# TensorE's order in a one-core graph kernel: masks and products of two steps taken together

## The chip, the cores and the metric

The program runs on one core of one Trainium2 chip. The metric is the device time in microseconds (us) of one execution, as the median of several runs; lower is better. The engines are TensorE (PE for its matmuls, PEld for its weight loads), VectorE (DVE), ScalarE (ACT), GpSimd (POOL) and SyncE (SP); SP and ACT issue the large DMAs.

## What is computed

Inputs are `x` (8192 x 64) and a sparse weighted adjacency matrix `adj` (8192 x 8192, f32, 268 MB, with `adj[i,i]` nonzero). Cut to what matters:

```python
Ax = adj @ x
x = _layernorm(x + 1.0 - 0.1 * x - 0.01 * sum(x * Ax, axis=1))      # call it h
node_support = concat([(A > 0) @ h, (A < 0) @ h])                    # A is adj without its diagonal
edge_output  = gru_cell(node_support, h, ...)
att = softmax(where(A > 0, e_plus, NEG_INF) ...)                     # one logit per row, from sums over (A > 0)
node_output  = gru_cell(att * A @ (h @ W), h, ...)
out = _layernorm(h + d[:, None] * edge_output + d[:, None] * node_output)   # d is the diagonal
```

So `adj` enters by two products with h-like operands: as values (`A @ h`) and as a mask (`(A > 0) @ h`), besides `A @ x` and a count of the nonzero elements of each row. h is known only after `A @ x` of its rows is.

## The kernel before

**Units and steps.** A block is 512 rows of `adj` (k = 0 to 15), a window 2048 of its columns (w = 0 to 3). A block and a window make a unit of 4 MB, and a unit has four steps of 512 x 512 elements. The ring in SBUF has three regions of one unit each. There are 416 steps, numbered n.

The first sweep (steps 0 to 255, 16 blocks of 16 steps) reads the whole matrix. Its steps are of kind FIRST (160 of them: product with x, and a count of signs) where h of the window isn't known yet, and BOTH (96: product with x and h side by side, masked product with h, count) where it is: none in blocks 0 to 3, the last 4 steps of blocks 4 to 7, the last 8 of blocks 8 to 11, the last 12 of blocks 12 to 15. The second sweep (steps 256 to 415, kind SECOND) reads again the units that had only been FIRST: product with h and masked product. It takes the blocks in alternation, 16 steps and 4 steps, later 12 and 8.

**One step.** SP and ACT each load half of a unit (`load_groups`, L299). DVE turns a step in place (`turn`, L979, 128 x 2048). ACT makes its mask, or for FIRST its signs, into one of two buffers (`scan`, L575 and L572; for BOTH a second pass at L581). PE runs `products(step)` (four logical matmuls: L789 for FIRST, L782 for BOTH, L793 for SECOND) and `masked(step)` (L810 with the mask, four matmuls of 128 x 512, and L821 for the count, four matmuls on 32 columns of the array each). The L789 and L793 matmuls use 64 of the array's columns each, one of a pair writing the low and one the high half of the output; L782 and L810 use all 128.

**What holds the order.** Each engine has its own order written out by hand, as a loop over n in which the step's own work comes first and then other pieces, each at a fixed distance from a block's first step, last step or from its `chain`. Semaphores join the engines:

- `scan(n)` waits for `turn(n)` and, since there are two mask buffers, for `masked(n - 2)`;
- `masked(n)` waits for `scan(n)`, `products(n)` for `turn(n)`;
- the first `products` of a block waits for the sums of the block two before it (`add_sums` on DVE, L1056 and L1058), as they share a PSUM bank;
- a region is asked for again by ACT two steps into the next unit (L678), after that scan has been issued.

**The chain of a block of the second sweep.** When a block's steps are done, its gates, softmax and layer norm run along the following steps. `chain` is an odd n for all 16 blocks, and they follow each other by 10 steps (273, 283, 293, ... 423). By distance from it: ACT copies the low halves (`lows`, +1, L630 and L631) and h rows (+2, L621); DVE adds the sums (+5, after `turn` of that step); PE does the logits (+3, L866), turns h (+4, L828), spreads the probabilities (+7, L885), and does the gates (+8 L892, +9 L901 to L905, +10 L910 and L911) and the turn back (+15, L917). ACT makes the reset gate (`reset_gate`, +11, L656), and DVE uses it (`reset`, +14, L1112 and L1116). So at step chain+1 of one block ACT has `lows` of that block and `reset_gate` of the one before, between two scans; and on DVE `reset` (+14) of the block before stands just ahead of the `turn` and `add_sums` (+5) of this one. In the first sweep `turn_x` (L828) comes at a block's second step, `outer_sums` (L851, L854) at its fourth, and DVE's `counts` (L1002) waits for the latter with all further turns behind it.

At n, PE takes `masked` of step n - 1, then `products` of step n, then what falls due at n.

Of the kernel before, what the change touches and what calls it, by code (L numbers as in the profile page):

```python
# [731 lines left out]
def tensor_program(pe, v):  # L732
    nc, plan, ps = v["nc"], v["plan"], v["ps"]
# [22 lines left out]
    def columns(step, i):  # L756
        return ring[:, step.unit.region, :, Q * (CPS * step.m + i):Q * (CPS * step.m + i + 1)]

    def products(step):

        n, block = step.n, step.block
        bank, other = block.number % 2, 2 + block.number % 2
        pe.wait_ge(v["s_turned"], n + 1)
        if n == 0:
            pe.wait_ge(v["s_weights_kept"], 13)
        if step.opens and block.number >= 2:
            back = block.number - 2
            if back < plan.K:
                pe.wait_ge(v["s_weighed"], 2 * (back + 1))
                if back >= 4:  # L770
                    pe.wait_ge(v["s_partials_saved"], 2 * (back - 3))
            else:
                pe.wait_ge(v["s_sums"], 2 * (back - plan.K + 1))
        if step.m == 0 and step.kind != SECOND:
            pe.wait_ge(v["s_x"][step.w], 16 * G)
        if step.m == 0 and step.kind != FIRST:
            pe.wait_ge(v["s_h_ready"], step.w + 1)
        end = n == block.end
        for i in range(CPS):
            c, rhs = CPW * step.w + CPS * step.m + i, columns(step, i)  # L780
            if step.kind == BOTH and not (step.opens_masked and i == 0):
                last = mm(ps[:, bank, :], both[:, c, :], rhs, start=False, stop=end and i == CPS - 1,  # L782
                          skip_group_check=True)
            elif step.kind == BOTH:
                mm(ps[LO, bank, :], xh[:, c, 0, :], rhs, start=False, stop=False, skip_group_check=True)
                last = mm(ps[HI, bank, :], xh[:, c, 1, :], rhs, start=True, stop=False, skip_group_check=True)
            elif step.kind == FIRST:
                o = ps[LO, bank, :] if i % 2 == 0 else ps[HI, other, :]
                last = mm(o, xh[:, c, 0, :], rhs, start=step.opens and i < 2, stop=end and i >= CPS - 2,  # L789
                          skip_group_check=True)  # L790
            else:
                o = ps[LO, bank, :] if i % 2 == 0 else ps[HI, bank, :]
                last = mm(o, xh[:, c, 1, :], rhs, start=step.opens and i < 2, stop=end and i >= CPS - 2,  # L793
                          skip_group_check=True)
        last.then_inc(v["s_products"], 1)

    def masked(step):

        n, block = step.n, step.block
        end = n == block.end  # L800
        pe.wait_ge(v["s_masks"], n + 1)
        if step.kind != FIRST:
            if step.opens_masked and step.kind == BOTH and block.k >= 5:
                pe.wait_ge(v["s_partials_saved"], 2 * (block.k - 4))
            if step.m == 0:
                pe.wait_ge(v["s_h_low"], step.w + 1)
            bank = MASKED if step.kind == BOTH else 2 + block.number % 2
            for i in range(CPS):
                c = CPW * step.w + CPS * step.m + i
                last = mm(ps[:, bank, :], parts[:, c, :], v["mask"][:, n % 2, i, :],  # L810
                          start=step.opens_masked and i == 0, stop=end and i == CPS - 1, skip_group_check=True)
        if step.kind != SECOND:
            if step.opens and block.k:
                pe.wait_ge(v["s_count_kept"], block.k)
            elif step.opens:
                pe.wait_ge(v["s_ones32_made"], 1)
            for i in range(CPS):
                marks = v["signs"][n % 2][:, i, :]
                if step.kind == BOTH:
                    marks = v["mask"][:, n % 2, i, :].bitcast(BF16)[:, 1::2]  # L820
                last = mm(ps[Q * i:Q * i + Q, COUNTS, :], v["ones32"][:, :], marks, start=step.opens, stop=end,  # L821
                          skip_group_check=True, tile_position=(0, Q * i))
        last.then_inc(v["s_masked"], 1)
# [8 lines left out]
    def turn_x(block):  # L832
        pe.wait_ge(v["s_rows_x_loaded"][block.k % 2], 16 * (block.k // 2 + 1))
        if block.k:
            pe.wait_ge(v["s_x_turned_kept"], block.k)
        turn_rows(v["xn"][:, block.k % 2, :, :], TURN).then_inc(v["s_x_turned"], 1)

    def outer_sums(block):

        k, g = block.k, block.k % 4  # L840
        pe.wait_ge(v["s_count_kept"], k + 1)
        pe.wait_ge(v["s_weighed"], 2 * (k + 1))
        if k:
            pe.wait_ge(v["s_counts_read"], k)
        else:
            pe.wait_ge(v["s_pick_made"], 3 + G)
            pe.wait_ge(v["s_consts"], 1)
        if k >= 4:
            pe.wait_ge(v["s_cfactor"], k // 4)
        for a in range(4):  # L850
            mm(ps[:, SMALL, CPW + a:CPW + a + 1], v["count"][:, P * a:P * a + P], v["pick4"][:, :],  # L851
               start=True, stop=True, skip_group_check=True)
        for c in range(CPW):
            last = mm(ps[Q * g:Q * g + Q, SMALL, c:c + 1], v["weighed"][:, Q * c:Q * c + Q], v["one"][:, :],  # L854
                      start=True, stop=True, skip_group_check=True, tile_position=(0, Q * g))
        last.then_inc(v["s_outer"], 1)

    def logits(block):
        pe.wait_ge(v["s_sums"], 2 * (block.i + 1))
        if block.i:  # L860
            pe.wait_ge(v["s_tanh_z"], block.i)
        else:
            pe.wait_ge(v["s_cfactor"], plan.W)
            pe.wait_ge(v["s_counts_read"], plan.K)
        for a in range(4):
            last = mm(ps[:, GATE_HN, a:a + 1], v["sums"][LO, P * a:P * a + P], v["va"][LO, 0, 0:1],  # L866
                      start=True, stop=True, skip_group_check=True)
        last.then_inc(v["s_logits_out"], 1)

    def turn_h(block):  # L870
        pe.wait_ge(v["s_h_rows"], 4 * (block.i + 1))
        if block.i:
            pe.wait_ge(v["s_state_part"], block.i)
        else:
            pe.wait_ge(v["s_x_turned_kept"], plan.K)
        turn_rows(v["xn"][:, block.i % 2, :, :], STATE).then_inc(v["s_h_turned"], 1)
# [31 lines left out]
    def gate_z(block):  # L908
        pe.wait_ge(v["s_h_part"], block.i + 1)
        mm(ps[LO, GATE_Z, :], v["w_edge"][:, 1, :], v["sums"][:, :], start=True, stop=True, skip_group_check=True)  # L910
        mm(ps[HI, GATE_Z, :], v["w_node"][:, 1, :], v["wsum"], start=True, stop=True,  # L911
           skip_group_check=True).then_inc(v["s_gate_z"], 1)

    def turn_back(block):
        pe.wait_ge(v["s_state"], block.i + 1)
        for a in range(4):
            last = mm(ps[:, BACK, D * a:D * a + D], v["state"][:, P * a:P * a + P], v["two"][:, :],  # L917
                      start=True, stop=True, skip_group_check=True)
        last.then_inc(v["s_turned_back"], 1)

    def missed():
# [2 lines left out]
        mm(ps[0:1, 2, 0:plan.K], v["one"][:, :], v["seen_k"][:, 0, :], start=True, stop=True,  # L924
           skip_group_check=True).then_inc(v["s_missed"], 1)

    for n in range(plan.tail):
        if 1 <= n <= plan.total:
            masked(plan.steps[n - 1])
        if n < plan.total:  # L930
            products(plan.steps[n])
        if block := plan.by_first.get(n - 1):
            turn_x(block)
        if block := plan.by_end.get(n - 4):
            outer_sums(block)
        if block := plan.by_chain.get(n - 15):
            turn_back(block)
        if block := plan.by_chain.get(n - 10):
            gate_z(block)
        if block := plan.by_chain.get(n - 3):  # L940
            logits(block)
        if block := plan.by_chain.get(n - 4):
            turn_h(block)
        if block := plan.by_chain.get(n - 7):
            spread(block)
        if block := plan.by_chain.get(n - 8):
            gate_of_h(block)
        if block := plan.by_chain.get(n - 9):
            gates_r_in(block)
        if n == plan.chains[-1].chain + 11:  # L950
            missed()
# [722 lines left out]
```

## Time and profile before

| | |
|---|---|
| median of 3 runs | 1634.13 us (1629.86 to 1638.35) |
| the profiled execution's own time | 1628.44 us |
| its span in the trace | 1626.7 us |
| mean granted TensorE clock | 0.98 |
| bytes moved, mean rate | 450.46 MB, 277 GB/s |

The profiled execution is 5.7 us under the median of the three runs, and its span 1.7 us under its own time. The first 50 us are loading; the last step's product starts at 1568.14 us, and what follows is the last chains alone.

### The profile page before, as it was taken

Reading aid. Unit: us, or ns where it says so; the run is one execution under the profiler, and the core shown is the slowest. Engines: PE = TensorE matmul, PEld = TensorE weight load, DVE = VectorE, ACT = ScalarE, POOL = GpSimd, SP = SyncE. Lnnn points to the kernel's source line nnn. Section 1 sums busy time; section 2 is a strip of 40 time slices with the busy share of each in tenths; the row PEclk is TensorE's granted clock in tenths of the full one; section 3 lists DMA queues with packets and bytes.
Section 4 is the critical chain, followed back from the end, with each engine's and each line's share of the span. In section 5 each row is a group of like instructions: output and inputs, shape, how many; then the busy total and the mean of one; then the engine's idle time right before and its main releaser. Section 6 shows DMA issues by size and latency. Waiting matters only on the chain.

```text
span 1626.7 us, 18816 instructions
## 1 busy us (share of the span) xinstructions
PE 1499.4 (92%) x7182; PEld 630.2 (39%) x7182; DVE 1103.4 (68%) x802; ACT 1149.4 (71%) x1307; POOL 222.1 (14%) x301
## 2 busy tenths in 40 slices
PE   0888988999989999999999998999999999999984
PEld 0222222334334444444444443444444444444432
DVE  2487878776785665675645538887777777878742
ACT  0776767787867987878878875776676777666660
POOL 3000000000010000010000000012233242333243
PEclk9999999999999999999999999999999999999995
DMA  9999999999987988967867867988888888998800
GB/s 270 267 367 367 368 363 327 314 331 337 325 285 238 316 274 264 309 230 235 279 228 238 271 207 251 344 292 287 300 292 271 288 297 282 298 301 270 268 20 8
DMA packets 240270, 450.46 MB, mean 277 GB/s; under 512 B 24496, under 2 KB 24512, under 8 KB 240176
## 3 DMA queue, kind: packets, MB, share of 16 engines
q1 hardware_dynamic: 122256, 219.20, 41.8%
q10 hardware_dynamic: 114048, 219.17, 40.2%
q0 software_dynamic: 3872, 10.85, 2.2%
q8 instruction: 58, 0.95, 0.2%
q14 instruction: 36, 0.29, 0.1%
HBM read 443.94 MB, written 5.24 MB: 276 GB/s over the span
## 4 chain that ended last, share of the span: by engine, by line
PE 71%; DMA 13%; DVE 5%; ACTq 3%; issue 3%; POOL 2%; ACT 1%; POOLq 0%; SPq 0%; DVEq 0%
PE ps L782 21%; PE ps L793 16%; PE ps L810 15%; DMA ring<-in_adj 13%; PE ps L789 7%; DVE ring L979 4%; PE ps L821 3%; ACTq L308 2%; PE ps L828 1%; ACTq L299 1%; PE ps L917 1%; PE ps L892 1%; PE ps L866 1%; PE ps L904 1%; PE ps L885 1%
## 5 line engine op out<-in xcount | busy, mean ns | idle before, releaser
L979 DVE STREAM_TRANSPOSE ring<-ring 128x2048 f32<-128x2048 f32 x416 | 934.6, 2285 | 183.7 <-DMA ring<-in_adj 144.4
L575 ACT ACTIVATE mask<-ring 128x2048 fp32r<-128x2048 uint32 x256 | 488.6, 1909 | 238.9 <-PE ps L810 151.1
L572 ACT ACTIVATE signs<-ring 128x2048 bf16<-128x2048 f32 x160 | 305.5, 1910 | 108.4 <-DVE ring L979 79.1
L789 PE MATMUL ps<-ring,xh 128*64 128x512 f32 x1280 | 320.7, 623 | 32.6 <-DVE ring L979 30.1
L782 PE MATMUL ps<-ring,xh 128*128 128x512 f32 x744 | 346.6, 608 | 0.0
L810 PE MATMUL ps<-mask,parts 128*128 128x512 f32 x1024 | 334.1, 448 | 0.4
L793 PE MATMUL ps<-ring,xh 128*64 128x512 f32 x1280 | 311.6, 608 | 6.1 <-DVE ring L979 4.5
L810 PEld LDWEIGHTS ps<-mask,parts 128*128 128x128 f32 x1024 | 180.2, 188 | 158.1 <-issue 105.9
L782 PEld LDWEIGHTS ps<-ring,xh 128*128 128x128 f32 x744 | 134.0, 190 | 162.6 <-issue 161.4
L581 ACT ACTIVATE junk<-ring 128x2048 bf16<-128x2048 f32 x96 | 181.9, 1894 | 0.0
L789 PEld LDWEIGHTS ps<-ring,xh 128*64 128x64 f32 x1280 | 79.3, 139 | 167.3 <-issue 117.3
L793 PEld LDWEIGHTS ps<-ring,xh 128*64 128x64 f32 x1280 | 78.0, 136 | 156.5 <-issue 145.9
L988 DVE TENSOR_TENSOR weighed<-ps,xT 64x512 f32<-64x512 f32 x32 | 21.9, 684 | 138.9 <-PE ps L782 138.4
L383 POOL DMA_DIRECT2D xn<-in_x x16 | 12.3, 774 | 683.9 <-PE ps L828 683.9
L821 PE MATMUL ps<-signs,ones 128*32 128x512 bf16 x640 | 66.2, 395 | 4.8 <-ACT count L597 2.8
L821 PEld LDWEIGHTS ps<-signs,ones 128*32 128x32 bf16 x640 | 17.7, 93 | 119.2 <-ACT signs L572 77.7
L1112 DVE SCALAR_TENSOR_TENSOR xh<-xh 128x512 f32<-128x512 f32 x16 | 15.4, 964 | 62.8 <-ACT xh L656 62.8
L575 ACT ACTIVATION_READ_ACCUMULATOR mask<-ring 128x1 f32 x256 | 47.7, 186 | 0.0
L421 POOL TENSOR_TENSOR ring<-ring,not_ident 128x512 f32<-128x512 f32 x16 | 20.5, 1280 | 177.3 <-DMA ring<-in_adj 177.3
L821 PE MATMUL ps<-mask,ones 128*32 128x512 bf16 x384 | 39.3, 399 | 0.0
L828 PEld LDWEIGHTS ps<-ident,xn 128*64 128x64 f32 x512 | 30.8, 140 | 17.8 <-issue 17.8
L828 PE MATMUL ps<-ident,xn 128*64 128x128 f32 x512 | 34.4, 278 | 0.0
(160 smaller groups left out, 912.5 us busy)
## 6 DMA issues: line engine op xcount, KB each, us to landing
ring<-in_adj SPq DMA_DIRECT2D x208, 1024.0 KB, 13.0
ring<-in_adj ACTq DMA_DIRECT2D x208, 1024.0 KB, 13.7
partial_sums<-sav POOLq DMA_DIRECT2D x12, 256.0 KB, 7.1
sav<-partial_sums POOLq DMA_DIRECT2D x12, 256.0 KB, 4.6
xn<-in_x POOLq DMA_DIRECT2D x16, 128.0 KB, 6.5
out<-yo POOLq DMA_DIRECT2D x16, 128.0 KB, 5.9
xh<-in_x SPq DMA_DIRECT2D x8, 128.0 KB, 19.1
xh<-in_x ACTq DMA_DIRECT2D x8, 128.0 KB, 19.9
```

The lines of the kernel that those rows point to most:

```text
L308: eng.dma_start(v["xh"][Q * g:Q * g + Q, CPW * w:CPW * w + CPW, 0, :], v["x"][WIN * w + BANK * g:WIN * w + BANK * g + BANK, :].rearrange(" ...
L572: sc.activation(v["signs"][n % 2][:, :, :].rearrange(chunked, i=Q), at, ACT.Sign, accum_out=v["sign_sum"][:, column:column + 1]).then_inc( ...
L575: sc.activation(v["mask"][:, n % 2, :, :].rearrange(chunked, i=Q), at.bitcast(U32), ACT.Sign, accum_out=v["seen"][:, column:column + 1]).t ...
L581: sc.activation(v["junk"][:, :].rearrange("p (f c i) -> p f c i", f=RB, i=Q), at, ACT.Sign, accum_out=v["sign_sum"][:, column:column + 1]) ...
L782: last = mm(ps[:, bank, :], both[:, c, :], rhs, start=False, stop=end and i == CPS - 1, skip_group_check=True)
L789: last = mm(o, xh[:, c, 0, :], rhs, start=step.opens and i < 2, stop=end and i >= CPS - 2, skip_group_check=True)
L793: last = mm(o, xh[:, c, 1, :], rhs, start=step.opens and i < 2, stop=end and i >= CPS - 2, skip_group_check=True)
L810: last = mm(ps[:, bank, :], parts[:, c, :], v["mask"][:, n % 2, i, :], start=step.opens_masked and i == 0, stop=end and i == CPS - 1, skip ...
L821: last = mm(ps[Q * i:Q * i + Q, COUNTS, :], v["ones32"][:, :], marks, start=step.opens, stop=end, skip_group_check=True, tile_position=(0, ...
L828: last = mm(ps[half, bank, P * a:P * a + P], rows[:, a, :], ident[:], start=True, stop=True, skip_group_check=True)
L979: ve.transpose(square, square).then_inc(v["s_turned"], 1)
L988: ve.tensor_tensor(out=v["weighed"][half, :], in0=ps[half, o, :], in1=v["xT"][half, k % 2, :], op=ALU.mult).then_inc(v["s_weighed"], 1)
```

## The change

PE alone gets another order. With `in_pairs = 0` the first branch never does anything; at each even n PE takes the masks of two steps and then the products of two. What falls due at an even or an odd n keeps its place in the loop, so the pieces of n and of n + 1 now follow each other with no step's work between them. No instruction is added or removed on any engine, and the other engines' orders stay.

```diff
+    in_pairs = 0
     for n in range(plan.tail):
-        if 1 <= n <= plan.total:
+        if n <= in_pairs:
+            if n:
+                masked(plan.steps[n - 1])
+            if n < in_pairs:
+                products(plan.steps[n])
+        if in_pairs < n <= plan.total and n % 2 == 0:
+            masked(plan.steps[n - 2])
             masked(plan.steps[n - 1])
-        if n < plan.total:
+        if in_pairs <= n < plan.total and n % 2 == 0:
             products(plan.steps[n])
+            products(plan.steps[n + 1])
         if block := plan.by_first.get(n - 1):
             turn_x(block)
```

PE's order before, in the second sweep, from the product of step 293 to that of step 296, which opens a block of 16 steps (`parts` is h split in two, `sums` a wait for `add_sums`):

```order
L793 MATMUL ps<-ring,xh 64x512 [waits turned]
L793 MATMUL ps<-ring,xh 64x512 x3
L910 MATMUL ps<-sums,w_edge 64x512 [waits h_part]
L911 MATMUL ps<-xh,w_node 64x512
L810 MATMUL ps<-mask,parts 128x512 [waits masks]
L810 MATMUL ps<-mask,parts 128x512 x3
L793 MATMUL ps<-ring,xh 64x512 [waits turned]
L793 MATMUL ps<-ring,xh 64x512 x3
L810 MATMUL ps<-mask,parts 128x512 [waits masks]
L810 MATMUL ps<-mask,parts 128x512 x3
L793 MATMUL ps<-ring,xh 64x512 [waits turned]
L793 MATMUL ps<-ring,xh 64x512 x3
```

The same place in the changed kernel, from the last gate piece on:

```order
L910 MATMUL ps<-sums,w_edge 64x512 [waits h_part]
L911 MATMUL ps<-xh,w_node 64x512
L810 MATMUL ps<-mask,parts 128x512 [waits h_low,masks]
L810 MATMUL ps<-mask,parts 128x512 x3
L810 MATMUL ps<-mask,parts 128x512 [waits masks]
L810 MATMUL ps<-mask,parts 128x512 x3
L793 MATMUL ps<-ring,xh 64x512 [waits turned]
L793 MATMUL ps<-ring,xh 64x512 x3
L793 MATMUL ps<-ring,xh 64x512 [waits turned]
L793 MATMUL ps<-ring,xh 64x512 x3
L810 MATMUL ps<-mask,parts 128x512 [waits masks]
L810 MATMUL ps<-mask,parts 128x512 x3
```

The mask of step 292 (the first L810 here) now comes after both products and both gate pieces; between it and the product of step 296 stand three masks and two products, where before there were three products, three masks and the L910 piece.

In the steps of kind BOTH (blocks 4 to 15) the changed order on PE reads so, masks of two steps and then products of two:

```order
L810 MATMUL ps<-mask,parts 128x512 [waits masks]
L810 MATMUL ps<-mask,parts 128x512 x3
L821 MATMUL ps<-mask,ones_64 32x512 x4
L810 MATMUL ps<-mask,parts 128x512 [waits masks]
L810 MATMUL ps<-mask,parts 128x512 x3
L821 MATMUL ps<-mask,ones_64 32x512 x4
L782 MATMUL ps<-ring,xh 128x512 [waits turned]
L782 MATMUL ps<-ring,xh 128x512 x3
```

The count on 32 columns stays between the masked products on 128: each step still goes from L810 to L821 and back to an instruction of 128 columns.

## Rows read from the trace of the kernel before

**Rows 1.** The page: the chain that ended last, by engine.

```profile
PE 71%; DMA 13%; DVE 5%; ACTq 3%; issue 3%; POOL 2%; ACT 1%; POOLq 0%; SPq 0%; DVEq 0%
```

**Rows 2.** Windows: stretch and length, busy of each engine, granted clock, DMA share, GB/s.

```profile
510.00:977.00 467.00, 466.20 (x2050) 209.88 (x2049) 272.66 (x151) 376.55 (x399) 11.90 (x14) 1.00 0.79 258
1049.00:1570.00 521.00, 519.99 (x2413) 227.08 (x2412) 395.40 (x370) 364.39 (x458) 149.37 (x193) 1.00 0.84 275
```

**Rows 3.** Timeline (start, length), weight loads and matmuls of one SECOND step.

```profile
1117.84 0.14 PEld L793 LDWEIGHTS ps<-ring,xh 128*64 128x64 f32 x2 [0.29 <-issue]
1118.27 0.14 PEld L793 LDWEIGHTS ps<-ring,xh 128*64 128x64 f32 x2 [0.29 <-issue]
...
1119.57 0.62 PE L810 MATMUL ps<-mask,parts 128*128 128x512 f32 x2
...
1119.80 0.62 PE L810 MATMUL ps<-mask,parts 128*128 128x512 f32 x2
```

**Rows 4.** Timeline of all engines, from the mask of step 292 to the product of 296.

```profile
1109.40 1.19 PE L810 MATMUL ps<-mask,parts 128*128 128x512 f32 x4
...
1110.69 1.91 ACT L575 ACTIVATE mask<-ring 128x2048 fp32r<-128x2048 uint32 x1 [2.14 <-PE ps L810]
...
1113.92 0.69 ACT L656 ACTIVATE xh<-ps,brz 128x512 f32<-128x512 f32 x1
...
1114.54 1.91 ACT L575 ACTIVATE mask<-ring 128x2048 fp32r<-128x2048 uint32 x1
1114.64 0.69 DVE L1112 SCALAR_TENSOR_TENSOR xh<-xh 128x512 f32<-128x512 f32 x1 [2.78 <-ACT xh L656]
...
1115.98 2.30 DVE L979 STREAM_TRANSPOSE ring<-ring 128x2048 f32<-128x2048 f32 x1
...
1117.36 1.94 PE L793 MATMUL ps<-ring,xh 128*64 128x512 f32 x8
...
1119.04 0.68 DVE L1058 TENSOR_TENSOR sums<-ps,lows 64x512 f32<-64x512 f32 x1
1119.23 1.20 PE L810 MATMUL ps<-mask,parts 128*128 128x512 f32 x4
...
1120.36 1.08 PE L793 MATMUL ps<-ring,xh 128*64 128x512 f32 x4
```

**Rows 5.** Timeline of PE, one step of kind BOTH.

```profile
540.47 3.70 PE L782 MATMUL ps<-ring,xh 128*128 128x512 f32 x8
543.60 1.49 PE L810 MATMUL ps<-mask,parts 128*128 128x512 f32 x4
545.02 0.41 PE L821 MATMUL ps<-mask,ones 128*32 128x512 bf16 x4
545.36 1.12 PE L782 MATMUL ps<-ring,xh 128*128 128x512 f32 x2
```

**Rows 6.** Timeline of PE and DVE, FIRST steps of block 5.

```profile
290.70 1.94 PE L789 MATMUL ps<-ring,xh 128*64 128x512 f32 x8
292.56 0.40 PE L821 MATMUL ps<-signs,ones 128*32 128x512 bf16 x4
292.89 1.94 PE L789 MATMUL ps<-ring,xh 128*64 128x512 f32 x8
...
300.03 1.05 PE L851 MATMUL ps<-pick,count 128*128 128x1 f32 x8
...
302.30 15.46 DVE L979 STREAM_TRANSPOSE ring<-ring 128x2048 f32<-128x2048 f32 x7
```

**Rows 7.** Timeline of DVE before step 276, the first opening that waits.

```profile
1038.37 6.70 DVE L979 STREAM_TRANSPOSE ring<-ring 128x2048 f32<-128x2048 f32 x3 [2.92 <-POOL ring L421]
```

**Rows 8.** Windows: granted clock (third last) after a wait of PE, and beside one.

```profile
256.00:260.00 4.00, 3.00 (x14) 0.47 (x11) 3.56 (x3) 1.72 (x3) 0.41 (x1) 0.58 1.06 364
...
1044.00:1048.00 4.00, 2.54 (x14) 1.20 (x12) 3.94 (x4) 3.00 (x4) 0.00 (x0) 1.00 1.07 354
```

**Rows 9.** Timeline of PE, the FIRST product in that first window.

```profile
259.94 3.67 PE L789 MATMUL ps<-ring,xh 128*64 128x512 f32 x8 [1.00 <-DVE ring L979]
```

## The prediction

> **What bounds the kernel now.** I read the page first, then windows, then the timeline step by step. PE holds 71% of the chain that ended last [rows 1]. By stretch [rows 2]: from 510 to 977 us PE is busy 466.2 of 467 us, and in the second sweep from 1049 to 1570 it is busy 519.99 of 521, both at a granted clock of 1.00. Before 510 us transfers and DVE pace most steps. So PE's own time per step counts in the second sweep and in the later blocks of the first, and there the question is what of a step is work and what is change-over.
>
> A SECOND step takes 3.00 us, from product to product: 1.87 to its mask and 1.13 from there (1117.36, 1119.23 and 1120.36) [rows 4]. The product's weight loads come 0.43 apart, four passes, 1.71 of work; the mask's matmuls start 0.23 apart [rows 3], four of them 0.92. What remains, 0.37, lies where PE goes from 64-column matmuls to 128-column ones and back. A BOTH step takes 4.89 us (540.47 to 545.36). Its product and mask are both 128 columns wide, and there is no gap between them: the first L810 is issued 3.13 after the first L782, before that one's eight passes of 0.43 are through. Only the ways to the 32-column count and back cost something [rows 5]. A FIRST step takes 2.19 (290.70 to 292.89) [rows 6].
>
> The Trainium skill, TensorEngine Tiling (Array Packing), section Key Properties, says that changing the tiling mode, not just the tile, drains the TensorE. The SECOND and BOTH steps above agree. By that rule alone pairing would be a plain gain.
>
> **What the change does, part by part.** No instruction is added, so every term is a change-over saved or a wait moved.
>
> *Second sweep, pairs.* Products of two steps follow each other in one mode, and so do the masks. A pair saves one change-over each way, 0.37 us. The lower bound is 0 (the wait between two steps' instructions might break the stream, though in BOTH the mask's wait doesn't), the upper 0.43 if masks run closer than 0.23. There are 80 pairs. In 14 of them the logits (128 columns) and the turn of h (64 columns) now meet directly: that puts one change-over each way back, so these save nothing. 66 x 0.37 = 24.4 us saved, if nothing waits.
>
> *Second sweep, openings.* This is what takes it back. Steps 296, 316, 336, 356, 376 and 396 open a block and wait for `add_sums` of the block two before, which stands on DVE after the turn of the step two further on. Read the path [rows 4]: mask of 292 issued at 1109.40; ACT's scan of 294 can start at 1110.69, since it needs that mask buffer; behind it on ACT are the lows and the reset gate, at 1113.92; DVE has waited 2.78 us for it and does `reset` from 1114.64, the turn of 298 from 1115.98, the sums until 1119.72. That is 10.32 us after the mask. PE comes to step 296 10.96 after the mask, so 0.6 us of slack is all there is. In the new order PE has between the mask of 292 and the product of 296 only mask 293, products 294 and 295, masks 294 and 295: 1.03 + 1.02 + 1.71 + 1.87 + 1.03 + 1.02 = 7.68 (a mask behind a change-over takes 0.34 to its second matmul and 3 x 0.23, one behind another mask 3 x 0.23 and 0.33 to the product, by [rows 3, 4]; mask and product of a pair otherwise as above). It waits 10.36 - 7.68 = 2.7 us, six times: 16.1 us. Bounds: 0 if the ACT work could be ahead, which its order excludes; 3.3, the whole of the shortening, if slack is fully kept.
>
> *The same pair of steps on ACT.* Between the two scans at chain+11 and chain+12 ACT has 3.85 us (1110.69 to 1114.54) instead of 1.9 [rows 4]. The second scan ends 7.05 after the earlier mask; PE wants it 6.66 after. 0.4 us more waiting at eight chains where no opening covers it: 3.4 us.
>
> *Steps 256 to 275.* DVE is behind after the layer norm of the last window, then 276 waits for a unit to land, for POOL and three turns [rows 7], and the sums after them: paced from the transfer, not from PE. Of the ten pairs' 3.7 us I keep 0.5: 3.2 lost.
>
> *The end.* The last 57 us run on latency, and start from the mask of step 412, which now comes behind product 413 and two gate pieces, 2.4 us later against PE's work. 1.8 us of the saving is given back.
>
> The second sweep so gives 24.4 - 16.1 - 3.4 - 3.2 - 1.8 = -0.1: nothing.
>
> *BOTH steps.* 48 pairs; the count still parts the masks, four change-overs in a pair as before: 0. Bounds 0.1 us a pair either way (the 0.16 between L810's end and L821 is the size of one): +-5 us. ACT's four passes a pair, 1.91 each as in [rows 4], are 7.6 of 9.8 us, so its bunching is covered; without that cover, each us more would be lost 48 times.
>
> *FIRST steps.* A pair would save 0.15 (product to sign count) and 0.12 (back), 0.27. From a block's first product to `outer_sums` it was 9.33 us (290.70 to 300.03); now two counts stand between instead of three (0.33, from 292.56 to 292.89), with two ways to a count fewer (0.15 each) and one way back (0.12): 0.75 less. After it DVE's `counts` has waited, and DVE turns at 2.21 a step (15.46 for 7) [rows 6], slower than the new 2.06 of PE. So only the first 0.75 counts, and 0.2 is lost after `outer_sums`, since two masks precede the next product. Blocks 0 to 3 are paced by DMA and gain nothing. In blocks 4 to 8 the request for the unit that they wait for moves with `outer_sums`: 5 x 0.75 = 3.8. In blocks 9 to 15: 7 x 0.55 = 3.9. Sum 7.7 us; bounds 0 (requests held back by ACT) and 160 steps' 80 x 0.27 = 22.
>
> **The sum.** 7.7 - 0.1 = 7.6 us less than the profiled execution's own 1628.4: 1620.8. That execution is 5.7 us under the median shown, so on the median's scale 1634.1 - 7.6 = 1626.5, given as 1627. (No change can be told from a change under 0.5%, 8.2 us, here.)
>
> **Rivals.**
> - *The openings don't wait*, or hardly: DVE or ACT finds slack that I don't see. For it: PE binds throughout the sweep at 519.99 of 521. Against: the 2.78 us that DVE waited for L656 starts from that mask [rows 4]. Then the 16.1 and the 3.4 us come on top of 7.6, 27 in all: 1607; with the pair at 0.43 and 5 us from BOTH, 1598. Chance 0.18.
> - *The waits at the openings cost the clock.* After a wait PE's granted clock fell to 0.58 from 256 to 260 us [rows 8], and a product took 3.67 us instead of 1.94 [rows 9]. Four us at 0.58 lose 1.7 us, eight lose 3.4; take 3. Six openings: 18 us, 1634.1 - 7.6 + 18 = 1644, slower by 0.6%. It decides from 1.3 us an opening on. Against: with 1.46 us of idle time at 1044 to 1048 the clock stayed at 1.00 [rows 8]. The Trainium skill, TensorE: Matmul & The Clock Gate, section HAM oscillation, tells of waits for transfers after which PE is throttled again; the first of these windows agrees, the second not. Chance 0.15.
> - *Nothing is saved by a pair*: the time between modes is issue, not a change-over. Then waits of 296 and the others stay under their slack only in part; up to 6 x 2 us are lost, and the 7.7 of the FIRST blocks is mostly not gained: 1634 to 1646. Chance 0.07.
> - *The steps wait for the matrix instead*, as PE runs faster than units land: DMA share is 0.84 in the second sweep [rows 2], so only single units come late; it makes the same 1627 to 1634 by another way. Chance 0.1.
>
> My forecast has 0.5. **Chances**: faster by over 0.5% is below 1626.0: all of the first rival and nearly half of my case, 0.42; within: 0.42; slower: 0.16. The range, 8 in 10: from 1603, between the first rival's two times, to 1641, which takes in the widths of BOTH and half of the clock rival.
>
> **What would show it.** Right: pairs of SECOND steps without a piece at 5.6 us instead of 6.0; at 296, 316 and so on an idle PE of 2 to 3 us before L793, released by DVE L1058; 20 steps of the second sweep, opening to opening, within 0.5 us of before; BOTH pairs at 9.8; a FIRST block's `outer_sums` 0.8 earlier after its first product; first sweep 5 to 9 us shorter. Wrong: no wait at the openings and 20 steps 3 us shorter; pairs at 6.0; a granted clock under 0.9 behind each opening; BOTH pairs far from 9.8.

## The result, and the profile after

| | before | after |
|---|---|---|
| median | 1631.99 us (1625.77 to 1638.35, 4 runs) | 1650.37 us (1644.02 to 1659.96, 4 runs) |
| the profiled execution's own time | 1628.44 us | 1644.02 us |
| its span | 1626.7 us | 1642.3 us |
| mean granted TensorE clock | 0.98 | 0.974 |

The ratio is 1.0117, 95% interval 1.0086 to 1.0148: the change makes the kernel 1.2% slower. The profiled execution of the changed kernel is the fastest of its four, 6.4 us under their median: the mean granted clock of the four is 0.974 (1644.02 us, the profiled one), 0.967 (1646.92), 0.967 (1653.81) and 0.963 (1659.96). What follows from the trace explains the profiled execution. The page of the changed kernel, busy time by engine and the chain that ended last (against [rows 1]):

```profile
PE 1480.0 (90%) x7182; PEld 645.1 (39%) x7182; DVE 1104.5 (67%) x802; ACT 1142.7 (70%) x1307; POOL 220.9 (13%) x301
...
PE 61%; DMA 15%; DVE 11%; issue 5%; ACTq 3%; POOL 3%; ACT 1%; POOLq 0%; DVEq 0%; SPq 0%
```

PE's part of the chain fell from 71% to 61%, DVE's rose from 5% to 11%. The windows of [rows 2] for the changed kernel (columns as there), and four short ones for the granted clock, third last:

```profile
510.00:977.00 467.00, 466.23 (x2056) 210.58 (x2055) 272.38 (x151) 378.44 (x405) 11.93 (x14) 1.00 0.80 262
1049.00:1570.00 521.00, 497.37 (x2374) 234.97 (x2372) 391.89 (x367) 349.99 (x443) 144.12 (x189) 0.99 0.84 275
1200.00:1209.40 9.40, 9.34 (x50) 5.03 (x50) 7.64 (x8) 4.32 (x6) 2.54 (x2) 0.82 0.99 325
1277.70:1285.40 7.70, 7.68 (x50) 4.54 (x50) 7.63 (x8) 4.32 (x6) 2.55 (x2) 1.00 0.98 322
1432.00:1441.40 9.40, 9.33 (x48) 5.03 (x48) 7.87 (x9) 3.78 (x6) 2.54 (x2) 0.82 1.01 342
1577.00:1592.00 15.00, 11.89 (x64) 7.62 (x64) 7.76 (x14) 9.28 (x16) 5.62 (x7) 0.82 0.00 1
```

The first sweep is as full as it was. In the second sweep PE is idle for 23.6 of 521 us where it was idle for 1.0, and in places its clock is lower. What it waits for from 977 to 1600 us, in the view of waits (total, times, longest; "issue" before L793 is a wait whose releaser the profile doesn't name, here the one for the sums):

```profile
PE ps L793 <- issue: 17.6, 7, 3.5
PE ps L828 <- DVE xh L1130: 6.4, 8, 1.3
PE ps L793 <- DVE ring L987: 4.8, 6, 2.8
PE ps L810 <- ACT mask L575: 4.8, 14, 0.3
```

The lines from L979 on are 8 higher than before: DVE's turn is L987, the sums L1064 and L1066, the reset L1120 and L1124, and the state part L1130 (L1122 before). The opening of step 296, timeline of all engines, against [rows 4]:

```profile
1113.66 2.09 PE L810 MATMUL ps<-mask,parts 128*128 128x512 f32 x8
...
1114.94 1.91 ACT L575 ACTIVATE mask<-ring 128x2048 fp32r<-128x2048 uint32 x1 [3.88 <-PE ps L810]
...
1115.68 3.65 PE L793 MATMUL ps<-ring,xh 128*64 128x512 f32 x16
...
1118.18 0.69 ACT L656 ACTIVATE xh<-ps,brz 128x512 f32<-128x512 f32 x1
...
1118.90 0.69 DVE L1120 SCALAR_TENSOR_TENSOR xh<-xh 128x512 f32<-128x512 f32 x1 [5.01 <-ACT xh L656]
...
1120.23 2.30 DVE L987 STREAM_TRANSPOSE ring<-ring 128x2048 f32<-128x2048 f32 x1
...
1120.81 1.20 PE L810 MATMUL ps<-mask,parts 128*128 128x512 f32 x4 [0.35 <-ACT mask L575]
...
1123.29 0.68 DVE L1066 TENSOR_TENSOR sums<-ps,lows 64x512 f32<-64x512 f32 x1
...
1124.08 2.80 PE L793 MATMUL ps<-ring,xh 128*64 128x512 f32 x12 [2.07 <-issue]
```

The masks of 292 and 293 come at 1113.66; ACT's scan of 294 waited 3.88 us for the first of them; DVE waited 5.01 us for L656; the sums end at 1123.97 and PE goes on at 1124.08, after 2.07 idle and 0.35 before its last mask. That is the path of the prediction, with 10.42 us from the mask of 292 to the product of 296, where it has 10.36.

One view that the forecast had no row for shows the rest. From the starts of products in PE's timeline I took the length of each two steps (even n to n + 2, with the pieces between them), as the median over the second sweep from step 276 on:

```
n mod 20   pieces (from chain)     before  after   difference (predicted)
 0, 10     spread, gates  +7 +8     7.91    7.55    -0.36  (-0.37)
 8, 18     turn back     +15        6.88    6.52    -0.36  (-0.37)
 2, 12     gates          +9 +10    8.70    8.48    -0.22  (-0.37)
 4         none           +1 +2     5.99    6.25    +0.26  (+0.03)
 6         logits, turn   +3 +4     7.84    8.58    +0.74  ( 0   )
 16        logits, turn   +3 +4     7.84    7.64    -0.20  ( 0   )
 14        none, opening  +1 +2     5.99    8.66    +2.67  (+2.33)
 sum of 20 steps                   74.64   76.23    +1.59  (+0.14)
```

Two of the medians hide a spread: at n mod 20 = 16 three of seven pairs took 9.33 us, and at 6 the pairs took 8.05 to 10.42. The longer ones at n mod 20 = 6 are new. PE's timeline at step 286, and DVE's from the turn on:

```profile
1088.11 1.05 PE L866 MATMUL ps<-va,sums 64*128 64x1 f32 x8
1090.04 1.09 PE L828 MATMUL ps<-ident,xn 128*64 128x128 f32 x16 [0.88 <-DVE xh L1130]
...
1087.02 2.29 DVE L987 STREAM_TRANSPOSE ring<-ring 128x2048 f32<-128x2048 f32 x1
1089.25 0.65 DVE L1130 TENSOR_TENSOR xh<-ps,xh 128x512 f32<-128x512 f32 x1
```

PE's turn of h (chain+4) writes into a PSUM bank that DVE's state part of the block before has first to read: the state part's place is chain+16 of that block, which is chain+6 of this one. PE got there late enough before. Now the turn is two masks and two products nearer to the chain's start, and waits 0.88 us for L1130.

### The profile page after: what moved, and what is told of

Same layout as the page of the kernel before. It is cut to its first block, busy times and chain, and to the rows that moved or that the text cites. A ratio compares the mean times of both kernels' runs of the same rounds, so it can differ in the third digit from the quotient of the medians.

```text
span 1642.3 us, 18816 instructions
## 1 busy us (share of the span) xinstructions
PE 1480.0 (90%) x7182; PEld 645.1 (39%) x7182; DVE 1104.5 (67%) x802; ACT 1142.7 (70%) x1307; POOL 220.9 (13%) x301
## 4 chain that ended last, share of the span: by engine, by line
PE 61%; DMA 15%; DVE 11%; issue 5%; ACTq 3%; POOL 3%; ACT 1%; POOLq 0%; DVEq 0%; SPq 0%
PE ps L782 20%; DMA ring<-in_adj 15%; PE ps L810 12%; PE ps L793 10%; DVE ring L987 7%; PE ps L789 7%; PE ps L821 3%; ACTq L308 2%; PE ps L828 2%; ACTq L299 1%; PE ps L917 1%; PE ps L854 1%; PE ps L785 1%; PE ps L851 1%; PE ps L885 1%
## 5 line engine op out<-in xcount | busy, mean ns | idle before, releaser
L987 DVE STREAM_TRANSPOSE ring<-ring 128x2048 f32<-128x2048 f32 x416 | 933.6, 2285 | 162.9 <-DMA ring<-in_adj 135.9
L789 PE MATMUL ps<-ring,xh 128*64 128x512 f32 x1280 | 316.5, 623 | 43.8 <-DVE ring L987 40.1
L782 PE MATMUL ps<-ring,xh 128*128 128x512 f32 x744 | 334.4, 602 | 0.0
L793 PE MATMUL ps<-ring,xh 128*64 128x512 f32 x1280 | 298.3, 607 | 22.5 <-issue 17.6
L810 PE MATMUL ps<-mask,parts 128*128 128x512 f32 x1024 | 302.8, 428 | 4.8 <-ACT mask L575 4.8
L810 PEld LDWEIGHTS ps<-mask,parts 128*128 128x128 f32 x1024 | 182.2, 189 | 117.7 <-issue 75.1
L782 PEld LDWEIGHTS ps<-ring,xh 128*128 128x128 f32 x744 | 138.3, 191 | 175.4 <-issue 172.2
L789 PEld LDWEIGHTS ps<-ring,xh 128*64 128x64 f32 x1280 | 82.3, 140 | 234.2 <-issue 121.7
L793 PEld LDWEIGHTS ps<-ring,xh 128*64 128x64 f32 x1280 | 87.3, 138 | 192.2 <-issue 178.4
L1120 DVE SCALAR_TENSOR_TENSOR xh<-xh 128x512 f32<-128x512 f32 x16 | 15.1, 947 | 88.5 <-ACT xh L656 88.5
L821 PE MATMUL ps<-signs,ones 128*32 128x512 bf16 x640 | 51.4, 384 | 1.0 <-ACT signs L572 1.0
L828 PE MATMUL ps<-ident,xn 128*64 128x128 f32 x512 | 35.8, 284 | 6.4 <-DVE xh L1130 6.4
L821 PE MATMUL ps<-mask,ones 128*32 128x512 bf16 x384 | 39.3, 399 | 0.0
L828 PEld LDWEIGHTS ps<-ident,xn 128*64 128x64 f32 x512 | 30.1, 141 | 16.3 <-issue 16.2
L821 PEld LDWEIGHTS ps<-signs,ones 128*32 128x32 bf16 x640 | 14.8, 93 | 48.2 <-issue 40.4
```

Of the source, the lines that this page charges most:

```text
L828: last = mm(ps[half, bank, P * a:P * a + P], rows[:, a, :], ident[:], start=True, stop=True, skip_group_check=True)
L987: ve.transpose(square, square).then_inc(v["s_turned"], 1)
```

## The experiments

All kernels but one start from the changed one. Where only some steps are paired, the loop reads as follows, and each experiment gives its `paired`:

```diff
+    def paired(m):
+        return ...
     for n in range(plan.tail):
+        if n % 2 == 0 and 2 <= n <= plan.total and paired(n - 2):
             masked(plan.steps[n - 2])
             masked(plan.steps[n - 1])
+        elif 1 <= n <= plan.total and not paired(n - 1):
+            masked(plan.steps[n - 1])
+        if n < plan.total and paired(n):
+            if n % 2 == 0:
+                products(plan.steps[n])
+                products(plan.steps[n + 1])
+        elif n < plan.total:
             products(plan.steps[n])
```

Stretches of the profiled executions, between the products of these steps (us; the first column is the time at which step 0 starts):

```
            0     -64    -144   -192   -256   -276  -296 -316 -336 -356 -376 -396 -412  -end
before     50.0  179.7  284.9  180.7  282.2   69.0  73.8 74.6 74.6 74.9 74.8 77.1 60.0  70.2
after      51.7  181.7  285.8  178.8  281.3   67.9  76.8 76.0 77.7 78.4 76.0 77.7 58.9  73.7
e1 first   50.0  181.2  288.3  178.9  281.3   69.2  73.8 74.6 74.7 74.6 74.6 74.6 60.0  70.0
e2 second  51.4  184.6  285.7  180.1  283.9   68.5  76.8 77.5 77.6 77.9 80.5 82.6 61.4  72.5
e3         50.5  183.1  285.2  178.8  281.3   64.7  77.8 81.3 80.0 81.6 84.1 83.1 69.4  76.5
e4         48.6  184.4  286.8  178.8  281.3   68.1  74.2 75.5 75.5 76.2 77.6 76.1 60.3  75.2
e5         49.0  181.3  290.6  180.0  281.3   64.8  73.3 73.9 74.0 73.9 74.3 74.3 59.5  76.7
e6         50.8  181.6  287.5  180.3  283.9   67.5  73.8 74.6 74.6 74.6 74.9 74.6 60.0  73.1
e7         47.7  182.3  281.5  179.2  281.3   67.4  71.9 72.8 72.8 75.6 72.8 74.2 58.9  70.0
e8         48.2  181.4  294.3  180.0  281.3   68.6  74.6 73.8 75.3 73.3 73.5 73.3 60.3  70.6
e9         49.9  185.4  284.9  179.1  281.3   67.9  73.6 73.3 73.3 73.3 73.2 73.3 58.6  69.2
e10        49.5  182.3  287.8  180.0  281.3   68.4  73.6 73.0 73.0 73.0 73.0 73.0 58.4  70.2
```

### Which sweep loses: e1 and e2

```diff
+        return m < plan.first_steps      # e1
+        return m >= plan.first_steps     # e2
```

> Pairs in the first sweep alone, the second in the order before. Theory W (the loss is new waits on PE in the second sweep: six openings of 2.8 us, eight waits of the turn of h of 0.8 us, and PE's clock after some of them): within 3 us of the kernel before, ratio 0.998 to 1.003, and the second sweep as before. Theory F (the first sweep loses, as its first 144 steps took 5 us longer in the changed kernel's trace): 8 to 18 us slower, ratio 1.005 to 1.011.

> Pairs in the second sweep alone. Theory W: 10 to 18 us slower than before, ratio 1.006 to 1.011, with waits of 2.8 us ahead of the products of steps 296, 316 and so on. Theory F: within 5 us of before.

With the first sweep's pairs alone the time is 1629.45 us, ratio 0.9976 (0.9951 to 1.0001); with the second sweep's alone 1652.58 us, ratio 1.0120 (1.0074 to 1.0166). e2's ratio is that of the changed kernel, so the loss is in the second sweep. The first gives 3.9 us by its ratio (from 8.0 us faster to 0.2 slower). In the table, the stretches that PE paces are shorter wherever they are paired: 178.8 to 180.0 for steps 144 to 191 (180.1 to 180.7 unpaired) and 281.3 for 192 to 255 (282.2 to 283.9 unpaired). Steps 64 to 143 vary by more (281.5 to 294.3 among kernels that are alike there), so nothing is to be read from them.

### Which wait: e3 to e6

e3 takes the sums two steps earlier (on DVE, and POOL's part of them), so that an opening needn't wait; e4 takes PE's turn of h two steps later; e5 does both; e6 does both in the kernel before, without pairs.

```diff
-        if block := plan.by_chain.get(n - 5):
+        if block := plan.by_chain.get(n - 3):
             add_sums(block)
...
-        if block := plan.by_chain.get(n - 4):
+        if block := plan.by_chain.get(n - 6):
             turn_h(block)
```

> The changed kernel with DVE's add_sums (and POOL's add_saved) at chain+3 instead of chain+5, so ahead of the reset that waits for ACT's reset gate. Theory W: the idle time of PE ahead of the opening products goes (6 x 2.8 us and what the clock lost behind them), so 17 to 24 us less than the changed kernel, and from 5 us under to 2 us over the kernel before. If the path over the reset isn't what holds the openings (rival: the turn of step 298 or the unit's landing alone does), at most 6 us less than the changed kernel. If only the clock matters, it changes less than 6 us too, with the drops elsewhere.

> The changed kernel with PE's turn of h at chain+6 instead of chain+4, so no longer right behind the logits and no longer waiting for the state part of the block before. Theory W: 5 to 8 us less than the changed kernel (8 waits of 0.8 us, and a change of mode less), still 8 to 13 us over the kernel before. Rival (the wait only moves to the next semaphore, as the state part is what is late): no difference of over 2 us.

> The changed kernel with both moves: add_sums at chain+3 and the turn of h at chain+6. In the run with the sums alone moved the wait at the openings went and one of 2.9 us ahead of the turn of h stood at all 15 blocks (for the state part of the block before, which DVE now reached a turn later). Theory W now: the loss is PE's early arrival at whatever DVE has not yet done of the chain, and with both places given room it goes: no PE wait of over 1 us in the second sweep's chains, 1619 to 1628 us, ratio 0.992 to 0.998. Rival (a third place then waits, the turn back or the gates): 1640 or more.

> The kernel before with the same two moves, PE's order of steps unchanged: control. If the moves are worth something only for the pairs: ratio 0.998 to 1.003. If they help by themselves, under 0.996, and the run above is not the pairs' merit.

| | median us | ratio (95%) |
|---|---|---|
| e3, sums earlier | 1681.36 | 1.0312 (1.0273 to 1.0351) |
| e4, turn of h later | 1646.13 | 1.0094 (1.0063 to 1.0125) |
| e5, both | 1627.66 | 0.9981 (0.9958 to 1.0005) |
| e6, both without pairs | 1632.11 | 0.9999 (0.9979 to 1.0019) |

e3 removes the wait of the openings and is slower still, where I had expected 17 to 24 us less. PE's wait from 977 to 1600 us, in e3:

```profile
PE ps L828 <- DVE xh L1130: 40.3, 13, 3.5
```

The sums at chain+3 reach DVE before the lows are there, and hold up the turns queued behind them, and the state part as well; PE's turn of h waits for that, 40.3 us in 13 waits. One of them, in e3's timelines of DVE and PE:

```profile
1122.82 4.49 DVE L987 STREAM_TRANSPOSE ring<-ring 128x2048 f32<-128x2048 f32 x2
1127.24 0.65 DVE L1130 TENSOR_TENSOR xh<-ps,xh 128x512 f32<-128x512 f32 x1
...
1128.04 1.09 PE L828 MATMUL ps<-ident,xn 128*64 128x128 f32 x16 [2.01 <-DVE xh L1130]
```

With the turn of h moved out of the way too (e5), the same early sums cost nothing: 1681 becomes 1628. So the opening's wait and the turn's wait are two separate ones, and each must go. e3 alone loses 31 us. e4 alone gives 4 by the medians (5 to 8 expected), with intervals that overlap; in its profile steps 276 to 395 take 455.1 us, where the changed kernel has 462.5. In e5 the sweep is faster than before (steps 276 to 395 take 443.7 us, 449.9 before), but the end is 6.5 us longer, where the turn back waits for POOL. PE's wait for POOL in e5, from 977 to 1600 us:

```profile
PE ps L917 <- POOL state L463: 14.5, 11, 6.3
```

e6 shows that the moves are worth nothing by themselves (0.9999): what e5 has over the changed kernel is the two waits, and with them the clock: between 1047 and 1560 us no stretch of e5's profile has a lowered one.

### Pairs only where they don't wait: e7 and e8

```diff
+        return m < plan.first_steps or m % 10 not in (2, 3, 4, 5)    # e7
+        return m < 292 or m % 20 not in (12, 13, 14, 15)             # e8
```

> Pairs in the whole first sweep, and in the second only at chain+5 to +8 (and by the pattern's repetition the same of every ten steps; steps with n % 10 of 6 to 9, 0 and 1), so that the masks ahead of the reset gate and the openings are released as before. Theory W: the first sweep's 4 us and 0.37 us for each pair that stands away from the logits, some 28 to 40 of them: 10 to 14 us; no new waits: 1618 to 1626, ratio 0.990 to 0.997. If any pair at all delays the chain: 1632 or more.

> The changed kernel with the two pairs ahead of each of the six openings (steps 292 to 295, 312 to 315, ... 392 to 395) taken singly. Theory W: 6 x 2.8 us and what the clock lost behind them come back, 12 pairs' saving of 0.37 us is given up: 12 to 18 us less than the changed kernel, 1632 to 1638. If the openings are not what costs: less than 5 us.

(The first text names the pairs of e7 by distance; by the edit they are chain+3 to chain+8.) e7 takes 1621.01 us, ratio 0.9939 (0.9916 to 0.9962), e8 1623.30 us, ratio 0.9941 (0.9921 to 0.9961). Leaving single the four steps ahead of each opening (and of the end), and nothing else, so takes 27 us from the changed kernel by the medians, and 18.7 us in steps 276 to 395 of the profiles (462.5 to 443.8). That is more than the 12 to 18 us expected; the profiles show 19.8 us for the whole second sweep with its end, and the rest of the 27 is in no trace. In both the last four steps are single, and the end is 70.0 and 70.6 us long as before the change, not 73.7. The turn of h still waits in e8, 5.9 us in 7 waits.

### The turn of h again, with openings single: e9 and e10

Both have the turn of h at chain+6 as in e4; e9 has the pairs of e8, e10 those of e7.

> Pairs everywhere but the four steps ahead of each opening from 292 on, and PE's turn of h at chain+6 instead of chain+4. My theory (two waits took the gain of the second sweep: the openings for add_sums, and the turn of h for DVE's state part of the block before): both are now gone, so 20 steps of the second sweep take 72.5 to 73.5 us (74.6 before; single openings alone 73.3 to 75.3), PE waits under 2 us in all for DVE at the turn of h, and the median is 1615 to 1620, some 4 us under the kernel that has single openings alone. Rival (the wait for the turn of h was only the place at which PE waited for something that is late anyway, and the turn back takes it over, as it did where both moves stood beside full pairs): the same time as single openings alone, 1621 to 1625, and the wait stands before L917 for POOL.

> Pairs in the whole first sweep, and in the second only from chain+3 to chain+8 (three pairs of ten steps), with PE's turn of h at chain+6 instead of chain+4, so that the logits (128 columns) and the turn (64 columns) no longer meet inside one pair. My theory (a pair in which logits and turn meet saves nothing since they put back a change between 64 and 128 columns each way): one more pair in each ten steps saves 0.37 us, 14 in all, 5 us: 1616 to 1619 beside 1621 with the same pairs and the turn at chain+4, and 20 steps take 72.1 to 72.5 instead of 72.8. Rival (the turn at chain+6 only moves where the change-over stands, or the turn back then waits for POOL): 1621 to 1625, 20 steps 72.8 or more.

e9 takes 1625.01 us, ratio 0.9940 (0.9917 to 0.9963), e10 1617.02 us, ratio 0.9894 (0.9873 to 0.9915). In e9's profile the waits for L1132 (the state part there) are gone and 20 steps take 73.2 to 73.6 us, nearly as the theory wanted; the median, though, is that of e8, the time of the rival, without the rival's wait (no wait before L917 until 1560 us). The 5.4 us that steps 276 to 411 have less in this profile than in e8's are not shown by the timed runs. e10 is the fastest kernel of the study, 1.1% under the one before. What PE waits for in it, up to 1600 us:

```profile
PE ps L917 <- POOL state L463: 9.5, 3, 6.5
PE ps L866 <- DVE sums L1068: 5.2, 1, 5.2
PE ps L793 <- DVE ring L989: 4.0, 5, 1.5
PE ps L793 <- issue: 3.3, 1, 3.3
```

Up to 1560 us only the last two are left. But the reason for which I expected it fell: 20 steps take 73.0 us, not 72.1 to 72.5 (e7, where nothing disturbs: 72.8). PE's timeline of one pair in e10:

```profile
1199.61 1.05 PE L866 MATMUL ps<-va,sums 64*128 64x1 f32 x8
1200.59 2.12 PE L810 MATMUL ps<-mask,parts 128*128 128x512 f32 x8
1202.64 3.65 PE L793 MATMUL ps<-ring,xh 128*64 128x512 f32 x16
1206.22 1.10 PE L917 MATMUL ps<-two,state 128*128 128x64 f32 x8
1207.26 0.99 PE L828 MATMUL ps<-ident,xn 128*64 128x128 f32 x14
```

The pair with the logits takes 6.61 us without the turn (7.63 with it in e7, the turn being 1.02): 0.21 saved in either. And behind L917 (128 columns) the turn L828 (64) costs 0.13 more than behind the logits: a pair there takes 7.68 in e10, while 6.53 in e7 and the turn's 1.02 make 7.55. So a meeting of logits and turn doesn't cost a whole pair's saving, and the move makes the turn dearer at its new place. That e10's median is 4 us under e7's fits the turn's waits, which e7 has in three places of its profile and e10 in none. This is e7's first, PE's timeline at step 346:

```profile
1299.22 1.09 PE L828 MATMUL ps<-ident,xn 128*64 128x128 f32 x16 [1.18 <-DVE xh L1132]
1300.24 3.69 PE L810 MATMUL ps<-mask,parts 128*128 128x512 f32 x8
```

Behind 1.18 us of waiting the two masks took 3.69 us instead of 2.11: 10.45 us for a pair that is 7.63 elsewhere. The two intervals all but touch (e10's ends at 0.9915, e7's begins at 0.9916), so how much this is worth isn't settled.

## Why the prediction was wrong, point by point

It forecast 1627 us, a second sweep that is even (-0.1) and a first that gains 7.7; 1650 lies beyond its range (to 1641) and beyond its dearest rival (1644 to 1646). In the profiles the second sweep with its end is 13.9 us longer (649.1 to 663.0), and what lies before step 256 is 1.8 longer, 1.7 of that before step 0. So of the 23.2 us by which it missed the profiled execution (15.6 longer, 7.6 shorter forecast) 13.8 are in the second sweep and the rest before it.

**What bounds the kernel, and what a pair saves: right.** PE paced, and a pair without waits saves 0.36 (0.37 predicted) at 24 of the 60 pairs of steps 276 to 395. Smaller at two kinds. The gate pairs save 0.22: L904 and L905 are 64*64 tiles between 128*64 ones, and where the step's masks stood between them and L910 before, they now follow each other (argued from the order, not tried alone). The logits pairs save 0.20, not 0. Together 12 x 0.15 lost and 6 x 0.20 gained.

**The openings: right in the mechanism, short in size.** A pair's 5.62 and the predicted 2.7 make 8.32; measured 8.40 at steps 294, 314 and 334, but 8.92 to 8.94 at 354, 374 and 394. There DVE's reset ran beside POOL's own piece of the sums, DVE and POOL in the timeline of the changed kernel:

```profile
1350.37 1.23 DVE L1120 SCALAR_TENSOR_TENSOR xh<-xh 128x512 f32<-128x512 f32 x1 [4.62 <-ACT xh L656]
...
1349.78 1.27 POOL L442 TENSOR_TENSOR lows<-lows,sav 128x512 f32<-128x512 f32 x1 [2.74 <-ACT lows L631]
```

1.23 us instead of 0.69, on the path that PE waits for. The six openings so cost 1.9 us more than the 14.0 that the prediction has for them after their own saving (15.9, difference of 2.41 three times, 2.96, 2.76 and 2.95).

**The same pair of steps on ACT: right in kind, 0.23 short.** At n mod 20 = 4 the pair is 0.26 longer than two single steps; predicted +0.03. The six of them make 1.4 us more. PE's single matmuls at one of them show most of it: the mask of step 325 starts at 1237.06, 0.72 us after the last matmul of the mask before instead of 0.23, and then takes 0.34 to its second matmul instead of 0.23. The delay is 0.49, not 0.4, and the 0.11 of starting anew wasn't in the sum.

**The steps that failed: the list of waits stopped at two, and the clock behind them was put at nothing.** The part on the second sweep names what comes to wait at the openings and at ACT's scans, and takes every other piece of PE to be ready. PE's turn of h was not: 3.4 us in steps 276 to 395 (+0.77, +0.74 and +0.75 at 286, 306 and 326, 0.75 taken at 346, and 0.22 at 366 and 386, each against the length before; against the 7.64 of such a pair without a wait it is 0.2 more). I followed only PE's masks and products to their releasers, not the pieces at chain+3 to chain+15, which come nearer to what they wait for as well. The clock's price behind a wait was known from [rows 8], stood among the rivals, and entered the sum at 0; measured it is 4.2 us, more than any of the other terms missed in these steps.

**The clock: a rival that I had priced and left out of the sum.** The view of a pair behind such a wait, PE's timeline at step 316:

```profile
1200.06 5.35 PE L793 MATMUL ps<-ring,xh 128*64 128x512 f32 x16 [2.08 <-issue]
1205.34 1.05 PE L866 MATMUL ps<-va,sums 64*128 64x1 f32 x8
```

Sixteen passes in 5.35 us instead of 3.65. Of the six openings from 296 to 396 two lowered the clock (316 and 376; 0.82 from 1200 to 1209.4 and from 1432 to 1441.4), four as long ones didn't (after 336 it is 1.00 from 1277.7 to 1285.4). It also fell at 276, behind 3.52 us of waiting for sums that stand on DVE behind three turns, and at 346 behind the turn of h. That is 1.55 to 1.7 us more than before each time, 6.6 in all; before there was one such place in this stretch (386, 2.45 us), so 4.2 more. The mechanism of the rival is real; its 3 us at each opening, 18 in all, are not in this profile. The Trainium skill, TensorE: Matmul & The Clock Gate, section HAM oscillation, speaks of PE being throttled again after waits for transfers; these waits are for DVE, and in the changed kernel's trace two openings agree with it where four don't.

How often it strikes differs between executions. e2 and e4 have the same waits of 2.1 to 2.6 us at these six openings; in e2's profile the clock falls at four of them (316, 336, 376, 396), in e4's at two (356, 396). Windows behind the waits at 336 and at 296 in e2, and at 356 in e4 (columns as in [rows 2]):

```profile
1286.10:1295.50 9.40, 9.35 (x50) 5.05 (x50) 7.87 (x9) 4.32 (x6) 2.54 (x2) 0.82 1.01 336
1131.00:1138.70 7.70, 7.65 (x50) 4.52 (x50) 7.63 (x8) 4.32 (x6) 2.55 (x2) 1.00 0.98 325
1349.40:1358.80 9.40, 9.37 (x38) 4.62 (x40) 7.87 (x9) 4.67 (x7) 2.54 (x2) 0.82 1.02 354
```

PE's order in steps 276 to 395 is the same in e2 as in the changed kernel, and they take 472.9 us there against 462.5: 10.4 us that do not come from PE's order. In e2 the clock is lowered also at the waits of 306, 366 and 386. The profiled execution of the changed kernel has the highest mean clock of its four (0.974, the others 0.963 to 0.967), so the others probably lost more than these 4.2 us by it; how much, no trace shows.

The terms add up for the profiled execution: for steps 276 to 395 the prediction's terms give +0.8 us, and gates +1.8, logits -1.2, ACT's pair +1.4, openings +1.9, turn of h +3.4, clock +4.2 and the 24 plain pairs' +0.3 make +12.6, which is what was measured (449.9 to 462.5). The split between the wait and the clock at step 346 is by the neighbours, where the wait stands alone.

**Steps 256 to 275, 396 to 411: nearly.** -1.1 and -1.1 us; predicted -0.5 and about -1.8.

**The end: 3.5 us longer.** The prediction gives 1.8 us back there, of which its two pairs save 0.7. Behind step 412 PE waits twice for DVE and then for POOL, timeline of the changed kernel:

```profile
1583.79 1.05 PE L866 MATMUL ps<-va,sums 64*128 64x1 f32 x8 [0.35 <-DVE sums L1066]
1586.09 1.44 PE L828 MATMUL ps<-ident,xn 128*64 128x128 f32 x16 [1.26 <-DVE xh L1130]
1588.70 1.97 PE L917 MATMUL ps<-two,state 128*128 128x64 f32 x8 [1.17 <-POOL state L463]
```

The clock is 0.82 from 1577 to 1592 us. That the last steps' pairs are the cause is shown by e7, e8 and e10, which have them single (70.0 to 70.6); how what goes beyond the prediction divides between waits and clock is not.

**BOTH: right.** A pair takes 9.79 to 9.81 us, 9.79 before: 0.

**FIRST: right in direction, too large in size.** PE's timeline of block 5 in the changed kernel, against [rows 6]:

```profile
294.24 3.65 PE L789 MATMUL ps<-ring,xh 128*64 128x512 f32 x16
297.73 1.04 PE L828 MATMUL ps<-ident,xn 128*64 128x128 f32 x16
298.70 0.61 PE L821 MATMUL ps<-signs,ones 128*32 128x512 bf16 x8
299.25 3.91 PE L789 MATMUL ps<-ring,xh 128*64 128x512 f32 x16
303.09 1.05 PE L851 MATMUL ps<-pick,count 128*128 128x1 f32 x8
```

From the block's first product to `outer_sums` it is 8.85 us, where it was 9.33: 0.48 less, not 0.75. The first pair takes 3.65 as it should, the second 3.91; the missing 0.27 is in it. The merged row hides a wait inside the pair: DVE's turn runs from 298.90 to 301.16, and the product of step 83 starts behind it, 0.64 us after the matmuls before it where 0.43 is their step:

```profile
301.22 1.94 PE L789 MATMUL ps<-ring,xh 128*64 128x512 f32 x8
```

So 0.21 of the 0.27 is a wait for DVE, which the prediction had expected only behind `outer_sums`. A block of steps 192 to 255 gains 0.23 us (70.56 to 70.33; predicted 0.55), one of 144 to 191 0.4 to 0.8. In the changed kernel's profile blocks 9 to 15 so gain 2.8 us of the 3.9 predicted. In blocks 4 to 8, which have the other 3.8, no gain can be read: blocks 0 to 8 are 2.9 us longer in that profile, and their length varies by more than that among kernels that are alike there. By e1 the whole first sweep gives 3.9 us by the ratio (-0.2 to 8.0), which is half of the 7.7 but does not exclude it.

## What to carry to other kernels

When one engine's order is changed, take each of its instructions, the small ones at fixed distances too, and set its new time against its releaser's; slack has to be found for every semaphore in the stretch and not only for the ones nearest to the change. Compare before and after by the length of each pair of steps at its place in the period: that separated a saving of 0.36 us from five costs that hid it, in one table. One profile is one execution: where waits cost the clock in some executions and not in others, a sum that closes to 0.1 us closes for that one alone, and the mean clocks of the timed runs hint at how typical it is. And a reordering need not be all or nothing: the same pairs kept out of the four steps around each chain's start (chain-1 to chain+2), with one piece moved, turned 1.2% slower into 1.1% faster (e10).

## What the runs showed of the hardware

- Matmuls of 64 and of 128 columns in turn: a way there and back costs 0.36 us; between 128*64 and 64*64 tiles the gate pairs lose 0.15 of it, which is argued from their order and not tried alone; the turn L828 (64 columns) costs 0.13 more straight behind L917 (128 columns) than straight behind the logits (64*128), where a pair's length shows nothing lost.
- A matmul that had to wait in the middle of a stream of masks (step 325) took 0.34 us to the next one instead of 0.23.
- The same DVE instruction of 128x512 elements took 0.69 us alone and 1.23 us beside a 1.27 us POOL operation of that size.
- Six waits of PE at the openings, 2.1 to 2.6 us long, lowered the granted clock in two cases, at 1.5 to 1.7 us each, and left it at 1.00 in four; in e2's profile it was four of the same six, in e4's two. No row tells the two kinds apart. Shorter waits lowered it too: 1.18 us in e7, and 0.88 us in e8, where the clock from 1244.1 to 1254 us is 0.83; the same wait of 0.88 us at step 306 of e8 left it at 1.00 (1170.3 to 1180 us).
